# Attention on one core: the second transposed tile of a pair step moves behind the value products

**Trace summary.** The page is one execution under the profiler, slowest core; times in us unless marked ns, Lnnn a source line. Parts: engine busy times, 40 slices in busy tenths (PEclk is TensorE's granted clock), DMA queues, the critical chain, the costliest instruction groups (busy, mean ns, idle before and its releaser), DMA issues. The chain is left out here.

```text
span 1704.9 us, 41228 instructions
## 1 busy us (share of the span) xinstructions
PE 1576.8 (92%) x13088; PEld 878.9 (52%) x13088; DVE 1445.7 (85%) x3106; ACT 1193.4 (70%) x1871; POOL 1346.4 (79%) x760
## 2 busy tenths in 40 slices
PE   4879998856999999999999999999999999889988
PEld 3435654433555555555555555555555555455666
DVE  8878988995889889888998989889898898576766
ACT  6536444546888888888888888888888888634531
POOL 6676846976999998999998998998999998543545
PEclk9899999987999999999999999999999999899999
DMA  5467866788999999999999999999999999300110
GB/s 172 141 178 190 223 163 176 197 227 183 200 191 232 197 188 233 192 198 225 200 194 220 206 191 222 205 188 225 198 201 204 233 194 164 94 19 7 25 32 25
DMA packets 735176, 296.52 MB, mean 174 GB/s; under 512 B 630192, under 2 KB 697778, under 8 KB 735104
## 3 DMA queue, kind: packets, MB, share of 16 engines
q1 hardware_dynamic: 732304, 292.17, 77.3%
q0 software_dynamic: 2048, 3.15, 0.9%
q10 hardware_dynamic: 768, 0.53, 0.1%
HBM read 101.34 MB, written 58.85 MB: 94 GB/s over the span
## 5 line engine op out<-in xcount | busy, mean ns | idle before, releaser
L1297 POOL TENSOR_TENSOR probs_lo<-probs 128x1024 bf16<-128x1024 f32 x512 | 955.8, 1893 | 102.5 <-ACT probs L1247 76.1
L1247 ACT ACTIVATE probs<-scores,neg_max 128x1024 f32<-128x1024 f32 x512 | 586.9, 1147 | 162.9 <-DVE neg_max L1160 161.0
L1160 DVE CUSTOM_DVE_ANT_0 scores<-score_ps,bias_tab 128x1024 f32<-128x1024 f32 x512 | 608.0, 1221 | 45.4 <-issue 41.6
L1066 PE MATMUL score_ps<-x 128*128 128x512 bf16 x1024 | 309.7, 384 | 40.6 <-DMA x<-qk_parts 20.4
L1105 PEld LDWEIGHTS turn_ps<-ident_bf,probs 128*128 128x128 bf16 x4096 | 250.9, 98 | 61.3 <-issue 1.4
L1105 PE MATMUL turn_ps<-ident_bf,probs 128*128 128x128 bf16 x4096 | 271.4, 219 | 0.0
L1124 PE MATMUL pv_ps<-probs_t_hi,v_hi_lo 128*64 128x512 bf16 x2048 | 257.4, 383 | 0.0
L1254 ACT COPY probs_t_hi<-turn_ps 128x1024 bf16<-128x1024 bf16 x256 | 253.6, 991 | 1.2 <-PE turn_ps L1105 1.2
L1071 PE MATMUL score_ps<-x 64*128 64x512 bf16 x1024 | 208.7, 382 | 0.0
L438 POOL TENSOR_TENSOR qk_parts<-rotated,qk_parts 128x1024 bf16<-128x1024 f32 x64 | 136.5, 2136 | 69.1 <-ACT qk_parts L864 68.7
L1176 DVE COPY probs_t_hi<-turn_ps 128x1024 bf16<-128x1024 bf16 x256 | 175.4, 685 | 2.4 <-PE turn_ps L1105 2.3
(11 more groups left out here) (237 smaller groups left out, 2245.9 us busy)
## 6 DMA issues: line engine op xcount, KB each, us to landing
x<-qk_parts SPq DMA_DIRECT2D x192, 256.0 KB, 3.4
qk_parts<-qk_parts SPq DMA_DIRECT2D x252, 128.0 KB, 2.6
v_hi_lo<-v_parts SPq DMA_DIRECT2D x64, 256.0 KB, 3.2
bias_tab<-bias_by_distance SPq DMA_DIRECT2D x64, 240.0 KB, 3.9
v_parts<-bias_tab SPq DMA_DIRECT2D x52, 256.0 KB, 3.5
probs_t_lo<-probs_lo SPq DMA_TRANSPOSE x512, 3.4
v_stacked<-v_three SPq DMA_DIRECT2D x72, 32.0 KB, 2.0
g<-in_x SPq DMA_DIRECT2D x4, 512.0 KB, 6.4
```

The lines of the kernel that those rows point to most:

```text
L1066: pe.matmul(sp_[n % 2][:, cs], QB[s][:, q], KK[s][:, cs], start=True, stop=False)
L1160: v.tensor_tensor_reduce(SB[n % 2][:], sp_[n % 2][:], TB[s][:, j:j + S], -SCALE, 3.0e38, ALU.add, ALU.min, neg_max[:, n % 16:n % 16 + 1]). ...
L1247: act.activation(PR[n % NP][:], SB[n % 2][:], ACT.Exp, bias=neg_max[:, m:m + 1], scale=-1.0, accum_out=row_sum[:, m:m + 1]).then_inc(exped, 1)
L1297: g.tensor_tensor(LQ[n % NL][:], PR[n % NP][:], PRB[n % NP], ALU.subtract).then_inc(low_made, 1)
```

**Old kernel.**

- median of 3 runs: 1705.5 us (1703.99 to 1708.77)
- profiled execution: 1706.62 us, span 1704.9 us
- PE busy: 1576.8 us (92%)
- DVE busy: 1445.7 us (85%)
- ACT busy: 1193.4 us (70%)
- POOL busy: 1346.4 us (79%)
- 800 to 900 us, inside the attention: PE, DVE, ACT, POOL busy: 98.70, 89.90, 83.75, 90.69 us
- exponentials, L1247 ACT x512: 586.9 us, mean 1147 ns
- copies of odd transposed tiles, L1254 ACT x256: 253.6 us, mean 991 ns
- copies of even transposed tiles, L1176 DVE x256: 175.4 us, mean 685 ns
- transposes, L1105 PE x4096: 271.4 us, mean 219 ns

**Task.**

```python
scores = jnp.einsum('bhqd,bhkd->bhqk', q, k) * SCALE
dist = jnp.abs(pos[None, :] - pos[:, None])
kb = -p * jnp.log1p(a * dist)
attn = jax.nn.softmax(scores + kb[None], axis=-1)
out = jnp.einsum('bhqk,bhkd->bhqd', attn, v)
out = out.transpose(0, 2, 1, 3).reshape(Bb, Ss, H * D)
return out @ out_w.T
```

**Patch.** TensorE turns the first tile of the pair between the two sets of scores as before, and the second behind the value products. ScalarE copies that second tile (always an odd one) as the first thing in its next step, instead of in the same step. The waits of both functions stay as they are.

```diff
@@ TensorE, step
                 if there(p + L_TURN):
                     turn(it, t)
-                    turn(it, t + 1)
                 if there(p + L_SCORE):
                     scores(it, n + 1)
...
                 if there(v):
                     by_v(it, v // M, v % M)
+                if there(p + L_TURN):
+                    turn(it, t + 1)
@@ ScalarE, step
-                if there(p + L_TURN):
-                    untile(it, t + 1)
+                if there(p + L_TURN - 1):
+                    untile(it, t - 1)
                 if there(p + L_SCORE):
                     exp(it, n)
```

**Forecast.** TensorE was taken to set the attention stage's pace. A net loss of 0.8 us in each of 64 halves, 51 us, took 1705.5 to about 1757 us; the forecast was 1755 us, range 1728 to 1783.

**After the run.** Slower: a run takes 4.0% more time than it did.

The changed kernel took 1775.11 us (1773.81 to 1780.2) against 1707.13 us of the kernel before on the same chip: a ratio of 1.0396, with a 95% interval from 1.0372 to 1.0419. That is 68 us more. The profiled execution has a span of 1772.4 us (1704.9 before) at a mean granted TensorE clock of 0.979 (0.977 before). Between 600 and 1400 us, inside the attention, the granted clock is 1.00 in both, so the clock has no part in the loss.

What follows compares the result with a forecast made beforehand.

Steps and rivals of the forecast that it cites:

- TensorE sets the pace, and little is to be won: Attention stage: TensorE's two-tile step takes about 4.1 us; it can win only its 0.2 us wait, in every second step.
- the other even step: The even step of a half in which no new half's value products begin; it was to win 0.2 us.
- The copy's place in ScalarE's order decides when it ends: ScalarE copies a half's last transposed tile behind both exponentials and the previous output's cast, ending about 3.2 us into the step.
- The products start when the copy ends: Each fourth step: a new half's value products, before 2.4 us in, wait for the last tile's copy and lose 0.8 us.
- The sum: First-products step grows about 1.0 us, the other even step wins 0.2 us: net 0.8 us for 64 halves, 51 us.
- The way to the other side: Earlier scores pull ScalarE forward, the copy precedes the products, two of four steps save 0.2 us: 1680 us; faster: 7%.

**Why the prediction was right: the copy waited behind ScalarE's other work.**

The prediction said slower, 1755 us with a range from 1728 to 1783; measured were 1775 us. Main cause: the first value products of each half (eight tiles of one head) wait for ScalarE's copy of the half's last transposed tile. TensorE idles 86.6 us for it, 64 times 1.35 us, where it idled 0 us before. With that copy alone moved ahead of one exponential, and TensorE's order left as the change made it, the kernel took 1706.5 us, the time of the kernel before (ratio 0.9993). With 0.29 us of extra ScalarE work right ahead of that copy it took 1795.4 us, and with the same work two steps away 1775.1 us. With TensorE's part of the change alone, where ScalarE copies the late tile ahead of both exponentials of the same step, the products hardly waited (1.3 us in all), but TensorE idled 1.68 us in each half for VectorE, which waited for ScalarE, and the kernel took 1855.1 us.

The kernel goes in steps of two tiles, four steps to a half. Point by point:

- **TensorE sets the pace, and little is to be won.** Right in the main. With the stall taken out, moving the eight transposes won nothing that the times could show (ratio from 0.9976 to 1.001); by the traces a half took 16.42 us instead of 16.48. The prediction had read TensorE's wait of 0.2 us for VectorE's minimum, seen once in its rows, as one in every second step, and so put a win of 0.2 us also in the third step of a half, the other one without output products ("the other even step"). Its rows did not show that. From 800 to 1300 us, about 30 halves, the view of waits of the kernel before has that wait once a half:

```profile
PE score_ps L1066 <- DVE neg_max L1160: 6.2, 30, 0.2
```

  That third step won 0.08 us (3.90 to 3.82), a term mis-sized by 0.12 us a half, 8 us in all. The 26 us that the prediction gave to a faster outcome rested on the same count of waits and were too many.
- **The copy's place in ScalarE's order decides when it ends.** Right, and well sized: 3.2 us into the step were forecast, and it ended 3.12 us in (905.61 against the step's first scores at 902.49). The tile was there at 902.65, but the copy started at 904.62. The Trainium skill (Perfetto Trace Analysis, section on the Tensor Engine instruction) says that ScalarE's queue is strictly first in, first out, and this trace agrees: the copy ran directly behind the exponential that the program puts ahead of it.
- **The products start when the copy ends.** This step was mis-sized. They started 0.24 us after it (905.61 to 905.85), and with the copy moved earlier again 0.23 us after it (906.16 to 906.39). With the gap, and the copy's end 0.08 us earlier than forecast, they started 3.36 us into the step and not 3.2, 0.16 us more a half, 10 us in all. The Trainium skill (Perfetto Trace Analysis, section on the DVE / Act engine instruction) says that the reported end is the write's acknowledgement, and that the semaphore update still has to spread after it; the gap agrees with that, though no run here separates the parts of it.
- **The sum.** The prediction added three terms for the step of the first products: 0.8 us for their later start, 0.45 us for the eight transposes now behind them, and 0.2 us off for the wait that goes. That is 1.05 us, which it rounded to "about 1.0"; the step grew by 1.15 us. The half's third step won 0.08 us instead of 0.2. Together that is 1.06 us a half instead of 0.8, which over 64 halves is the 17 us between the forecast loss of 51 us and the measured one of 68 us.
- **The way to the other side** was that earlier scores pull ScalarE forward until the copy is done before the products. They pulled it forward by about 0.46 us (the copy ended 3.58 us into its step before, 3.12 us after). But TensorE was ready for the products 2.01 us into the step (904.50), so another 1.11 us was missing.

**What to carry to other kernels.**

Before an operation is moved later on one engine, look up who consumes its result, and then at which place of the consumer's own program order the consuming instruction stands. An engine that is 68% busy, as ScalarE was here, can still be the late one at one point of the loop, if longer work stands in its queue ahead of the one short copy that the bottleneck waits for. Here moving that copy by one place in the order was worth 69 us, and moving eight transposes on the engine that is full nothing that the times could show. In the sum, add the gap between one engine's end and the next one's start (0.24 us here), and count a small wait in every step that is said to have it.

**What the runs showed of the hardware.**

The wait for an engine's result costs more than the time to its reported end: 0.23 to 0.24 us passed between the end of ScalarE's copy and the start of TensorE's waiting matmul, in the changed kernel and in the one with that copy moved ahead of an exponential.

With TensorE's part of the change alone, the granted TensorE clock fell in some of the halves. The view of windows of that kernel (busy time and count of PE, PEld, DVE, ACT and POOL, granted clock, DMA share, GB/s):

```profile
902.00:905.00 3.00, 2.70 (x22) 1.50 (x24) 2.09 (x7) 2.40 (x4) 2.20 (x2) 0.74 0.95 193
905.00:907.00 2.00, 2.00 (x16) 0.91 (x14) 1.67 (x5) 0.00 (x0) 2.00 (x2) 0.53 0.73 129
907.00:912.00 5.00, 4.95 (x51) 2.48 (x49) 3.12 (x7) 3.28 (x5) 1.57 (x2) 1.00 0.52 96
```

and of two whole halves:

```profile
942.46:961.00 18.54, 16.55 (x167) 8.78 (x169) 14.99 (x39) 13.93 (x23) 15.02 (x9) 1.00 0.82 170
922.33:942.46 20.13, 18.14 (x167) 9.56 (x169) 15.05 (x39) 13.93 (x23) 15.03 (x9) 0.92 0.76 156
```

From 905 to 907 us the clock stood near its lower level of 1.2 GHz, after TensorE had idled 1.68 us ahead of the scores at 902.20. Of the 64 halves, 12 took 20.13 us, and the others in the steady part 18.54 us. The half with a mean clock of 0.92 took 1.59 us longer than the one at 1.00, though each opens behind the same 1.68 us of idle time. So such a stall brings the lower clock in some halves only. Its length alone does not decide it: with 0.29 us of extra ScalarE work ahead of a half's last copy TensorE idled 1.66 us in each half, and the granted clock was 1.00 from 600 to 1400 us. What decides it is open. In the changed kernel, whose stall is 1.35 us, the granted clock was 1.00 in each of the four steps shown.
